# A graph-attention kernel on one core: rows loaded a slot ahead, dots at the slot's end, all low halves on VectorE

### What is the reference?

```python
mask = adjacency_matrix.astype(jnp.float32) + jnp.eye(n, dtype=jnp.float32) > 0
for l in range(attn_w.shape[0]):
    si = x @ attn_w[l, :d]
    sj = x @ attn_w[l, d:]
    scores = si[:, :, None] + sj[:, None, :] + attn_b[l]
    scores = jnp.where(scores >= 0, scores, 0.2 * scores)
    scores = jnp.where(mask, scores, -jnp.inf)
    attn = jax.nn.softmax(scores, axis=-1)
    agg = jnp.einsum('bij,bjd->bid', attn, x)
    h = layernorm(x + agg, g1[l], beta1[l])
    ff = jax.nn.gelu(h @ W1[l] + b1[l], approximate=False) @ W2[l] + b2[l]
    x = layernorm(h + ff, g2[l], beta2[l])
...
x = _layernorm(x + _L0_gnn_ref(x, adj, ...), axis=-1)
```

### What does the change do?

The rows get two buffers, by the parity of the unit, and are loaded for the unit `n`, one further ahead than `w`; the mask or the adjacency of `n` is loaded in the same slot, behind the store of the mask of `w`. VectorE computes three of the four dot pairs of `n` at the end of the slot, and the fourth in the next slot behind the second low half; the scores and shifts stand behind the fourth and fifth low halves. All eight low halves of the hidden rows are on VectorE, in order, and `feed` takes them in order. ScalarE rounds each hidden block right behind its GELU, and runs the leaky step ahead of the split of the rows. The probabilities overwrite the scores. TensorE spreads `s_j` at block 3 rather than 6. GpSimd scales the first two row blocks of `prev` behind the b2 sum.

```diff
-POOL_LO = (2, 5)
...
-        x_t = sb("x_t", [P, NT, D])
+        x_t = sb("x_t", [P, 2, NT, D])
-        prob = sb("prob", [P, NT, N])
...
-        x_in = sem("x_in")
+        x_in = [sem("x_in_even"), sem("x_in_odd")]
...
# sync
+            def load_rows(u):
+                source, layer_before = source_of_x(u)
+                if u.has_before(2):
+                    sp.wait_ge(dotted, u.at - UNIT)
+                    sp.wait_ge(x_lo_set, u.at - UNIT)
+                load_x(x_t[:, u.parity], source, layer_before, x_in[u.parity])
...
-                if w and not w.is_first():
-                    load_prepare(w)
+                if n and not n.is_first():
+                    load_rows(n)
...
                 if w and w.layer == 0:
                     store_mask(w)
+                if n and not n.is_first():
+                    load_mask(n)
...
# gpsimd
-                if u:
-                    hidden_lo(u, 0)
                 if u:
                     add_b2(u)
+                if prev:
+                    scale_rows(prev, 0)
...
                     rstd_of(v.at, 0, moments1, mv1, var1, rstd1, rstd1_set, 4)
-                if u:
-                    hidden_lo(u, 1)
                 if prev:
-                    scale_rows(prev, 0)
+                    shift_rows(prev, 0)
                 if v:
                     rstd_of(v.at, 1, moments1, mv1, var1, rstd1, rstd1_set, 4)
-                if prev:
-                    shift_rows(prev, 0)
...
# scalar
-                    nc.scalar.activation(prob[:, t, :], score[:, t, :], ACT.Exp, bias=shift[:, t:t + 1],
+                    nc.scalar.activation(score[:, t, :], score[:, t, :], ACT.Exp, bias=shift[:, t:t + 1],
...
-                    if u and k > 0:
-                        hidden_hi(u, k - 1)
+                    if u:
+                        hidden_hi(u, k)
...
-                if u:
-                    hidden_hi(u, FT - 1)
...
                 if w:
+                    leaky(w)
                     split_x(w)
-                    leaky(w)
...
# tensor
-                terms = [(g, w, k) for k in VEC_LO[:-1] + list(POOL_LO) + VEC_LO[-1:]
+                terms = [(g, w, k) for k in range(FT)
...
-                    if w and k == 6:
+                    if w and k == 3:
                         spread_sj(w)
...
# vector
                 for k in range(FT):
-                    if u and k in VEC_LO:
+                    if u:
                         hidden_lo(u, k)
...
-                    if w and k in (1, 2):
-                        dots(w, 2 * k - 2)
-                        dots(w, 2 * k - 1)
+                    if w and k == 1:
+                        dots(w, NT - 1)
...
-                    if w and FT - NT <= k < FT - 1:
-                        scores(w, k - (FT - NT))
+                    if w and k == 3:
+                        scores(w, 0)
+                        scores(w, 1)
+                    if w and k == 4:
+                        scores(w, 2)
+                        scores(w, 3)
+                        shifts(w)
                 if v:
                     residual1(v, 1)
                     moments(v.at, 1, y1_set, y1_row, stats1, mv1, moments1)
-                if w:
-                    scores(w, NT - 1)
-                    shifts(w)
...
                 if v:
                     h_lo(v, 0)
                     h_lo(v, 1)
+                if n:
+                    for t in range(NT - 1):
+                        dots(n, t)
```

More of the change, by code:

```diff
@@ L59, in has_before, with loads_of_parity @@
         return self.at >= n * UNIT
+    def loads_of_parity(self):
+        return self.at // (2 * UNIT) + 1
     def first_of_layer(self):
@@ L220, in gnn_program @@
         hid_hi_set = sem("hid_hi_set")
-        hid_lo_vec = sem("hid_lo_vec")
-        hid_lo_pool = sem("hid_lo_pool")
+        hid_lo_set = sem("hid_lo_set")
         ff_done = sem("ff_done")
@@ L234, in gnn_program @@
         normed3 = sem("normed3")
-        VEC_LO = [k for k in range(FT) if k not in POOL_LO]
         N_PARAMS = 5
@@ L275, in unit @@
                 return Unit(i // B, i % B * UNIT, i % 2, B) if 0 <= i < L * B else None
-            for i in range(-2, L * B + 2):
-                slot(unit(i - 2), unit(i - 1), unit(i), unit(i + 1), unit(i + 2))
+            for i in range(-3, L * B + 2):
+                slot(unit(i - 2), unit(i - 1), unit(i), unit(i + 1), unit(i + 2), unit(i + 3))
         block = ctx.enter_context(nc.Block())
@@ L307, in load_x, with load_mask @@
                     sp.wait_ge(stored, layer_before)
-                    sp.dma_start(tile[:, :, :].rearrange("p t d -> p (t d)"), source).then_inc(signal, 16)
+                    sp.dma_start(tile.rearrange("p t d -> p (t d)"), source).then_inc(signal, 16)
                 else:
-                    sp.dma_start(tile[:, :, :], source).then_inc(signal, 16)
-            def load_prepare(u):
+                    sp.dma_start(tile, source).then_inc(signal, 16)
+            def load_rows(u):
                 source, layer_before = source_of_x(u)
+                if u.has_before(2):
+                    sp.wait_ge(dotted, u.at - UNIT)
+                    sp.wait_ge(x_lo_set, u.at - UNIT)
+                load_x(x_t[:, u.parity], source, layer_before, x_in[u.parity])
+            def load_mask(u):
                 at = u.at
@@ L316, in load_prepare @@
                     adj_source = node_rows(adj_rows, u.graph16 * (N // UNIT))
-                    if u.is_first():
-                        load_x(x_t, source, layer_before, x_in)
                     if u.has_before():
@@ L330, in load_prepare @@
                         .then_inc(masked, 16)
[L331 to L335, removed]
             def store_mask(u):
@@ L350, in load_residual @@
                     sp.wait_ge(y1_set, at)
-                load_x(x_res, source, layer_before, x_res_in)
+                load_x(x_res[:, :, :], source, layer_before, x_res_in)
             def load_first(u):
@@ L394, in _ @@
             sp.dma_start(attn_b_bc[:, :], attn_b.partition_broadcast(P)).then_inc(attn_in[0], 16)
-            load_prepare(Unit(0, 0, 0, B))
+            load_rows(Unit(0, 0, 0, B))
+            load_mask(Unit(0, 0, 0, B))
             load_weights(0)
@@ L399, in _, with slot @@
                 sp.dma_start(b1_col[:, :, :], b1.rearrange("l (k p) -> p l k", p=P)).then_inc(b1_in, 16)
-            def slot(old, prev, u, v, w):
+            def slot(old, prev, u, v, w, n):
                 if v and v.first_of_layer() and v.layer > 0:
                     load_weights(2 * v.layer + 1)
-                if w and not w.is_first():
-                    load_prepare(w)
+                if n and not n.is_first():
+                    load_rows(n)
                 if v:
@@ L447, in split_x @@
                 pool.wait_ge(x_hi_set, u.at + UNIT)
-                tt(x_lo[:, :, :], x_t[:, :, :], x_hi[:, :, :], ALU.subtract).then_inc(x_lo_set, UNIT)
+                tt(x_lo[:, :, :], x_t[:, u.parity], x_hi[:, :, :], ALU.subtract).then_inc(x_lo_set, UNIT)
             def rstd_of(u_at, pair, moments, mv, var, rstd, signal, of):
@@ L518, in shift_first @@
                         .then_inc(first_shifted, steps(1, NT))
[L520 to L526, removed]
             nc.gpsimd.memset(ident[:, :], 0.0).then_inc(ident_set, 1)
@@ L632, in exps @@
                 if u.has_before():
-                    act.wait_ge(turned, u.at)
                     act.wait_ge(recip_set, u.at)
@@ L637, in exps @@
                     act.wait_ge(leaked, u.at + steps(t + 1, NT))
-                    nc.scalar.activation(prob[:, t, :], score[:, t, :], ACT.Exp, bias=shift[:, t:t + 1],
+                    nc.scalar.activation(score[:, t, :], score[:, t, :], ACT.Exp, bias=shift[:, t:t + 1],
                                          accum_out=denom[:, t:t + 1]).then_inc(prob_set, steps(1, NT))
             def split_x(u):
-                act.wait_ge(x_in, u.at + UNIT)
+                act.wait_ge(x_in[u.parity], u.loads_of_parity() * UNIT)
                 if u.has_before():
                     act.wait_ge(agg_done, u.at)
-                nc.scalar.activation(x_hi[:, :, :], x_t[:, :, :], ACT.Copy).then_inc(x_hi_set, UNIT)
+                nc.scalar.activation(x_hi[:, :, :], x_t[:, u.parity], ACT.Copy).then_inc(x_hi_set, UNIT)
             def prob_hi(u, jt):
@@ L667, in gelu @@
                     free %= FT
[L668 to L671, removed]
+                    act.wait_ge(hid_lo_set, back + steps(free + 1, FT))
                 act.wait_ge(hid_done, u.at + steps(k + 1, FT))
@@ L785, in turn_prob @@
                     mm = nc.tensor.transpose(ps_turn[jt % 2][:, it * P:(it + 1) * P],
-                                             prob[:, it, jt * P:(jt + 1) * P], ident[:, :])
+                                             score[:, it, jt * P:(jt + 1) * P], ident[:, :])
                 mm.then_inc(turned, steps(1, NT))
@@ L832, in feed @@
```

(14 more changed lines are left out.)

### Where does the old version spend its time?

The page is one execution under the profiler, slowest core; times in us unless marked ns, Lnnn a source line. Parts: engine busy times, 40 slices in busy tenths (PEclk is TensorE's granted clock), DMA queues, the critical chain, the costliest instruction groups (busy, mean ns, idle before and its releaser), DMA issues.

```text
span 1684.9 us, 34698 instructions
## 1 busy us (share of the span) xinstructions
PE 1557.9 (92%) x10560; PEld 1411.2 (84%) x10560; DVE 1383.2 (82%) x3550; ACT 1210.2 (72%) x2095; POOL 1148.5 (68%) x1553
## 2 busy tenths in 40 slices
PE   3999999999999899999999999989999999999995
PEld 2888888888888888888888888878888888888885
DVE  6688878888888788887887888788888888888874
ACT  5677777777777677667777677667777777777753
POOL 3367767775676666665666566676777787877786
PEclk9899999999999999999999999999999999999998
DMA  6422242223221321122112211221122211221121
GB/s 209 157 88 76 76 137 89 76 85 129 89 76 60 107 86 51 51 69 83 51 52 80 72 51 51 97 80 64 51 82 81 90 64 65 87 101 63 64 64 51
DMA packets 72940, 137.13 MB, mean 81 GB/s; under 512 B 7216, under 2 KB 44976, under 8 KB 72752
## 3 DMA queue, kind: packets, MB, share of 16 engines
q1 hardware_dynamic: 72752, 134.90, 23.7%
HBM read 101.33 MB, written 33.55 MB: 80 GB/s over the span
## 4 chain that ended last, share of the span: by engine, by line
DVE 36%; PE 30%; issue 24%; POOL 4%; ACT 3%; DMA 1%; DVEq 1%; POOLq 0%; ACTq 0%; SPq 0%
PE ps_hid L771 10%; PE ps_acc L838 10%; DVE hid_lo L997 6%; PE ps_turn L785 5%; DVE dot_junk L900 5%; DVE h L981 4%; DVE dot_junk L903 3%; DVE score L916 3%; PE ps_turn L850 3%; DVE stats L958 3%; DVE mv L962 2%; POOL rstd L456 2%; ACT hid_hi L682 2%; DVE h L975 2%; DVE ps_acc L975 2%
## 5 line engine op out<-in xcount | busy, mean ns | idle before, releaser
L838 PE MATMUL ps_acc<-w_hi,hid_hi 128*128 128x256 f32 x1536 | 449.2, 292 | 66.4 <-DVE h L981 56.9
L838 PE MATMUL ps_acc<-w_hi,hid_lo 128*128 128x256 f32 x1536 | 434.3, 283 | 0.0
L838 PE MATMUL ps_acc<-w_lo,hid_hi 128*128 128x256 f32 x1536 | 434.3, 283 | 0.0
L675 ACT ACTIVATE hid<-ps_hid,b_col 128x512 f32<-128x512 f32 x384 | 263.1, 685 | 166.6 <-PE ps_hid L771 164.8
L838 PEld LDWEIGHTS ps_acc<-w_hi,hid_hi 128*128 128x128 f32 x1536 | 291.3, 190 | 81.2 <-DVE h L981 66.6
L771 PE MATMUL ps_hid<-ht_hi,w_hi 128*128 128x512 f32 x768 | 315.8, 411 | 0.0
L454 POOL TENSOR_TENSOR var<-mv,eps_t 128x2 f32<-128x2 f32 x224 | 70.1, 313 | 358.2 <-DVE mv L962 358.0
L771 PE MATMUL ps_hid<-ht_hi,w_lo 128*128 128x512 f32 x768 | 305.1, 397 | 0.0
L771 PE MATMUL ps_hid<-ht_lo,w_hi 128*128 128x512 f32 x768 | 304.6, 397 | 0.0
L997 DVE TENSOR_TENSOR hid_lo<-hid,hid_hi 128x512 fp32r<-128x512 f32 x288 | 263.3, 915 | 48.4 <-ACT hid_hi L682 48.1
L838 PEld LDWEIGHTS ps_acc<-w_lo,hid_hi 128*128 128x128 f32 x1536 | 292.1, 190 | 0.0
(11 more groups left out here) (75 smaller groups left out, 3497.3 us busy)
## 6 DMA issues: line engine op xcount, KB each, us to landing
adj_t<-in_adj SPq DMA_DIRECT2D x16, 1024.0 KB, 6.9
x_mid<-x_new SPq DMA_DIRECT2D x32, 512.0 KB, 3.0
no_edge<-masks SPq DMA_DIRECT2D x32, 512.0 KB, 4.7
x_t<-x_mid SPq DMA_DIRECT2D x32, 512.0 KB, 4.2
x_res<-x_mid SPq DMA_DIRECT2D x32, 512.0 KB, 5.2
x_t<-in_x SPq DMA_DIRECT2D x16, 512.0 KB, 6.3
masks<-no_edge SPq DMA_DIRECT2D x16, 512.0 KB, 3.0
x_res<-in_x SPq DMA_DIRECT2D x16, 512.0 KB, 7.3
```

Source lines behind the costliest of these rows:

```text
L675: nc.scalar.activation(hid[:, k % G_RING, :], ps_hid[k % F1_BANKS][:, :], ACT.Gelu, bias=b1_col[:, u.layer, k:k + 1]).then_inc(hid_set, st ...
L838: mm = nc.tensor.matmul(ps_acc[pair][:, half * D:(half + 1) * D], g[:, k, cols], w[:, k, :], start=(n == 0), stop=(n == len(terms) - 1))
```

### What were the times without the change?

| what | value |
|---|---|
| time, median of 3 runs | 1688.54 us (1687.94 to 1688.58) |
| time of the profiled execution | 1686.65 us |
| its span in the profile | 1684.9 us |
| TensorE matmuls busy | 1557.9 us, 92% |
| VectorE busy | 1383.2 us, 82% |
| ScalarE busy | 1210.2 us, 72% |
| GpSimd busy | 1148.5 us, 68% |
| mean granted TensorE clock | 0.989 |
| chain that ended last, by engine | VectorE 36%, TensorE 30%, issue 24% |

### What did the forecast say?

TensorE is nearly full in steady slots and VectorE sets what remains; about 2 us earlier on VectorE, some 1 us left beside GpSimd, in each of 46 slots gives 46 us less: 1,642 us, between 1,608 and 1,682.

### What happened to the run time?

The kernel now needs 2.6% less time.

The changed kernel took 1643.28 us, median of four runs (1643.11 to 1645.02), beside 1688.56 us for the kernel before on the same chip: ratio 0.9738, 95% interval [0.9724, 0.9753], 45.3 us less. The profiled execution's span fell from 1684.9 to 1641.5 us.

What follows compares the result with a forecast made beforehand.

Steps and rivals of the forecast that it cites:

- The mechanism: First normalization: VectorE reaches it earlier, shortening the third row block feed's wait for h, 56.9 us in 46 waits.
- The lead on VectorE: Ahead of the first normalization: 4.57 - 0.8 - 1.3 - 1.3 + 0.8, about 2 us earlier, some 1 us left beside GpSimd.
- Two more low halves and GpSimd beside them: VectorE's FFN rows: two added low halves cost 1.3 us, and GpSimd's work stretches two by 0.5 us each.
- almost without a gap: Steady slots: VectorE runs with hardly any idle time and sets what nearly full TensorE leaves.
- The step that failed: Slot length: 1 us of VectorE's earlier start shortens each of 46 slots, 46 us in all.
- a smaller wait: Waits such as the turning of h, 18.1 us: nothing counted, since layer 3's third normalization adds work on both engines.
- head start: ScalarE's rounding behind each GELU: lets VectorE's first low half start perhaps 0.8 us sooner.
- The scores' early place: VectorE ahead of the second residual: another score and the shifts move there, costing about 1.3 us.
- All low halves on VectorE: VectorE ahead of the first normalization: two low halves are added there, costing 1.3 us.
- The rival: Slot's end: GpSimd stretches moved dots to 3.4 us, 1.2 past the gap; 48 slots longer, about 1,745 us; slower, chance 0.11.

### Why was the prediction right, and where its terms were not?

The time was 1643.3 us where 1,642 was forecast. The mechanism, VectorE reaching the first normalization of `v` earlier, was right; that the sum came out so near is luck, since terms that were off by 6 to 9 us cancelled, and in the third layer the gain came another way.

**The main cause.** VectorE gets to the first normalization earlier, because three of the four dots have left its run ahead of it for the gap before the low halves of the probabilities. With VectorE's dots and scores (and TensorE's spread of `s_j`) put back in their old order and all else as changed, the kernel took 1687.2 us, the time of before (ratio 1.0001): that order holds 44 of the 45 us. The wait of TensorE's feed (the FFN's second product) for h, which the normalization writes, fell from 56.9 to 0.9 us, and VectorE's gap ahead of the probabilities' low halves from 114.3 to 15.7. With the scores alone put back, plain slots of the first two layers took 33.0 us, and 34.1 with the dots put back too, beside 32.9 and 32.7 in the changed kernel: there most of the gain is that of the dots.

**The third layer is not the dots' gain.** Its plain slots took 33.12 us, and 33.17 with the old order put back, beside 34.03 before. In 410 us of that layer TensorE waits 13.2 us for the low halves of the probabilities in the changed kernel, and 14.2 us for h with the old order: the order gave the one wait for the other, and the 0.9 us a slot come with the rest of the change; with which part was not separated. With two low halves back on GpSimd the layer's slots took 34.80 us.

**The lead on VectorE was larger than forecast.** The forecast was about 2 us from VectorE's own work, less 1 us for GpSimd's work on the low halves. The second residual came 1.7 us earlier in the slot read, and 1.9 to 2.2 us on the mean of each layer's plain slots. Two more low halves and GpSimd beside them were counted at 2.3 us; but all eight took 5.8 and 5.6 us a slot in the first two layers, where VectorE's six had taken 5.5, and 6.4 in the third. A wait that the forecast didn't have took part of this back: VectorE stands 1.3 and 0.9 us a slot in the first two layers ahead of the fourth low half, whose rounding isn't done. Nor did VectorE run almost without a gap before, as was said: it was busy for 84% of a stretch of the second layer.

**The step that failed is what was made of that lead.** The forecast let 1 us of it shorten each of 46 slots. Plain slots gave 0.62, 0.85 and 0.91 us in the three layers, 34 us over 43 of them where 43 were forecast. In the first two layers h as a whole came only 0.56 and 0.85 us earlier, since its last step, which the forecast didn't look at, grew from 1.8 or 2.0 to 3.2 and 3.0 us beside GpSimd's 2.57 us subtraction of the rows' low part. GpSimd, rid of its two low halves, gets there earlier and meets the step in full. With that one instruction held until h is written, the step took 0.87 us and the kernel 1606.4 us, 37 us less than with the change as it was. The wait for h was thus partly moved, from the feed to the turning of h (18.1 to 43.7 us), which the forecast had left out as a smaller wait.

**The borders and the ends.** The four slots at the layer borders, counted like the others at 1 us each, gave 9.8 us; with the old order put back 3.8 of these stayed, and the cause wasn't traced. The end gave 2.6 us and the start cost 2.8, which the forecast left out.

**Two parts were taken for details and are conditions.** ScalarE's rounding behind each GELU was counted as 0.8 us of head start; with it alone put back the kernel took 1774.2 us, 131 us more, because VectorE then idles 2.5 us a slot in the first two layers and 1.7 in the third ahead of the fourth low half, where the dots used to stand. (The head start itself was as forecast: the first low half came 0.8 us sooner.) The scores' early place was counted as a cost of 1.3 us on VectorE; with the scores alone put back the kernel took 1706.6 us, since in the third layer a load queued behind the last score held GpSimd for 4.64 us in the slot read, and its work then met the dots; TensorE stood for 4.2 us there, and its granted clock fell to 0.50 behind that. The parts of this change don't add up one by one: without VectorE's order the rest is worth nothing, and without the early rounding the change is a loss of 86 us.

**All low halves on VectorE.** This was counted as a cost of 1.3 us, and nothing was counted for relieving GpSimd. With two of them put back on GpSimd, in its order of before, the kernel took 1650.7 us, so it is worth 7 us in all, as a loss of about 0.8 us a slot in the first two layers (11.4 and 11.7 us) and a gain of 1.7 us a slot in the third (23.6 us) with some 4 us at the borders.

**The rival.** That GpSimd would stretch the moved dots past the gap came true in part in the third layer, where three pairs took 3.0 us in the slot around 1335 us (3.4 were reckoned) and TensorE waited 13.2 us in 12 slots for the low halves behind them. It did not in the other two: in the second layer's slot three pairs took 2.3 us, from 840.27 to 842.60.

### What carries over to other kernels?

When work is taken off an engine, look at what it will reach sooner, and which instruction of another engine that will then meet: here it cost 37 us, and one wait gave them back. When a block is moved out of an in-order engine's run, list what it had been covering (a rounding, a queued load); those producers have to come earlier in the same change, or the gap opens. A change of several parts is judged by taking each out of the whole, and stage by stage, since a net of 7 us can be 23 lost and 30 gained.

### What did the runs show of the hardware?

In these traces a VectorE instruction with both large inputs in SBUF is held while GpSimd works, and longest by one long GpSimd instruction: the last normalization step (two instructions) took 0.87 us with GpSimd idle, 1.83 beside GpSimd's additions of 128x256, and 3.00 beside a single subtraction of 128x1024 that took 2.57 us. The step with one of its inputs in PSUM took 0.88 us beside GpSimd's 1.44 us multiplication. The Trainium skill, page "SBUF — State Buffer", section "Who interferes with whom", says that "A DVE instruction with two SBUF inputs contends with a GpSimd instruction that reads SBUF" and that one with at most one SBUF input, outside the 2-port modes, does not; this case's trace agrees on both, by the numbers just given, for scalar_tensor_tensor, and on the first for the dots as well (0.42 us alone, 2.57 beside the same subtraction).
